# Transformer sandwich on eight cores: the last iterations get their own instruction order, and the closing feed-forward chains of the two blocks are staggered

**Trace summary.** How to read it: one execution, slowest core, us unless ns; L and a number is a source line. 1 busy time by engine, 2 the same in 40 slices (tenths; PEclk the granted TensorE clock), 3 DMA queues, 4 the chain that set the end, 5 groups by cost and what they waited for, 6 DMA issues and landing times.

```text
span 366.6 us, 15370 instructions; the slowest of 8 cores (360.5 to 366.6 us)
## 1 busy us (share of the span) xinstructions
PE 339.9 (93%) x6455; PEld 285.9 (78%) x6455; DVE 247.5 (68%) x585; ACT 216.5 (59%) x463; POOL 157.1 (43%) x237
## 2 busy tenths in 40 slices
PE   7888999999999999999999999999978797879994
PEld 7666888888888888888888888888757565769983
DVE  5649677887787787768877887787552638244265
ACT  2545876687667767766876687678446442521041
POOL 4504554554466336644554654366444300331123
PEclk9999999999999999999999999999998668966599
DMA  6021101022000101010210012100200000000000
GB/s 200 6 52 40 61 4 32 2 62 62 4 2 30 62 14 49 4 32 2 62 61 4 3 33 59 52 12 3 72 2 2 0 4 2 2 0 0 3 0 30
DMA packets 4393, 10.28 MB, mean 28 GB/s; under 512 B 637, under 2 KB 1989, under 8 KB 4326
## 3 DMA queue, kind: packets, MB, share of 16 engines
q1 hardware_dynamic: 3794, 8.94, 7.9%
q10 hardware_dynamic: 532, 0.37, 0.5%
HBM read 9.04 MB, written 0.26 MB: 25 GB/s over the span
## 4 chain that ended last, share of the span: by engine, by line
PE 86%; DVE 5%; issue 4%; ACT 2%; POOL 2%; DVEq 0%; POOLq 0%; ACTq 0%
PE banks L486 12%; PE banks L621 12%; PE banks L457 10%; PE banks L609 9%; PE banks L552 7%; PE banks L567 7%; PE banks L560 6%; PE banks L533 4%; PE banks L505 3%; PE banks L585 3%; PE banks L441 3%; PE banks L576 2%; PE banks L521 2%; DVE scores_masked L1159 2%; PE banks L744 2%
## 5 line engine op out<-in xcount | busy, mean ns | idle before, releaser
L1159 DVE TENSOR_TENSOR scores_masked<-banks,causal 128x1024 f32<-128x1024 f32 x88 | 103.5, 1218 | 27.0 <-PE banks L457 26.7
L1465 POOL TENSOR_TENSOR ln_rstd<-ln_var_eps,minus_half 128x2 f32<-128x2 f32 x22 | 15.4, 701 | 89.3 <-DVE ln_var_eps L1182 89.2
L486 PE MATMUL banks<-scores_masked,v_padded 128*32 128x128 f32 x1408 | 46.6, 284 | 0.6 <-issue 0.3
L621 PE MATMUL banks<-w_ffn,ff_feat 128*128 128x128 f32 x352 | 45.8, 286 | 0.0
L457 PE MATMUL banks<-phi_q_by_parity,phi_k 32*64 32x128 f32 (+1 forms) x1408 | 42.9, 338 | 2.9 <-DVE scores_masked L1159 1.7
L621 PEld LDWEIGHTS banks<-w_ffn,ff_feat 128*128 128x128 f32 x352 | 43.9, 202 | 0.1
L895 ACT ACTIVATE lines_squares<-banks,b_qk 128x256 f32<-128x256 f32 x92 | 36.3, 477 | 10.0 <-PE banks L533 10.0
L486 PEld LDWEIGHTS banks<-scores_masked,v_padded 128*32 128x32 f32 x1408 | 40.0, 114 | 1.9 <-issue 1.0
L971 ACT ACTIVATE ff_feat<-banks,tables_by_feature 128x256 f32<-128x256 f32 x88 | 36.9, 475 | 6.7 <-PE banks L609 5.3
L457 PEld LDWEIGHTS banks<-phi_q_by_parity,phi_k 32*64 32x64 f32 x1408 | 27.7, 133 | 14.6 <-issue 4.5
L912 ACT ACTIVATE phi_q<-banks 128x512 f32<-128x512 f32 x22 | 13.2, 598 | 39.1 <-PE banks L552 39.1
(11 more groups left out here) (152 smaller groups left out, 764.3 us busy)
## 6 DMA issues: line engine op xcount, KB each, us to landing
w_ffn<-packed_w_ffn SPq DMA_DIRECT2D x6, 512.0 KB, 4.3
layer_rows<-packed_layer_rows SPq DMA_DIRECT2D x5, 512.0 KB, 3.8
w_attn<-packed_w_attn SPq DMA_DIRECT2D x5, 256.0 KB, 2.7
x_in_tok<-x SPq DMA_DIRECT2D x4, 128.0 KB, 4.6
q_int<-packed_q_int SPq DMA_DIRECT2D x1, 384.0 KB, 3.4
layer_rows<-packed_layer_rows SPq DMA_DIRECT2D x1, 320.0 KB, 5.7
out<-x_tok SPq DMA_DIRECT2D x2, 128.0 KB, 1.8
layer_rows<-packed_layer_rows ACTq DMA_DIRECT2D x1, 192.0 KB, 5.1
```

Of the source, the lines that this page charges most:

```text
L486: ins = nc.tensor.matmul(attn_bank(f)[to:to + 32, CH * s:CH * s + CH], VP[:, buf, s, 8 * f + 2 * g + par, :], SM[:, f, g, 1 - s, :, par, : ...
L621: ins = nc.tensor.matmul(chunks("W2", t)[:, s, :], Y[:, t % 2, f, CH * s:CH * s + CH], WD[:, l, f, :], start=(f == 0), stop=(f == FT - 1))
L1159: nc.vector.tensor_tensor(SM[:, f, 2 * pair:2 * pair + 2].rearrange("p g s h a i -> p g s (h a i)"), by_chunk_, MASK[:, :, :, :, :].rearra ...
```

**Starting point.**

| | us |
|---|---|
| median of 3 runs | 368.28 (366.84 to 369.0) |
| profiled execution | 368.37 |
| its span on the slowest core (core 5) | 366.6 |
| spans of the other cores | 360.5 to 365.8 |
| PE / PEld / DVE / ACT / POOL busy | 339.9 / 285.9 / 247.5 / 216.5 / 157.1 |

**Task.**

```python
# x: (4, 1024, 128), six layers, 16 heads of 8, features M = 16
def layer(out, l):
    q, k, v = out @ Wq[l] + bq[l], out @ Wk[l] + bk[l], out @ Wv[l] + bv[l]      # by head
    Qp, Kp = favor_phi(q, omega[l]), favor_phi(k, omega[l])  # exp(+-u - |x|^2/2)
    # causal linear attention in chunks of 128 tokens:
    #   num = tril(Qp Kp^T) V + Qp kv_pre ; den = rowsum(tril(Qp Kp^T)) + Qp ksum_pre
    a = (num / (den + 1e-6)) @ Wo[l] + bo[l]
    h1 = layer_norm(out + a, g1[l], be1[l])
    y = relu(h1 @ W1[l] + bf1[l]) @ W2[l] + bf2[l]
    return layer_norm(h1 + y, g2[l], be2[l])

x = x + _layernorm(six_layers(_layernorm(x)))
h = _layernorm(x)
for blk in range(3):            # 128x128 weights, 4-bit with a scale per 16, plus rank-32 LoRA
    y = gelu(_layernorm(qlora(h, 2 * blk)) * ln_gamma[blk] + ln_beta[blk])
    h = qlora(y, 2 * blk + 1) + h
x = x + _layernorm(h)
```

**Modification.** The steady loop now ends with iteration 18, and everything from there on is written out as a list for each engine, with a bank for each step chosen by hand. In it the feed-forward parts and the feature transposes of the last blocks of layer 5 (L0 to L3) are placed between the steps of P0, P1, O0 and O1. Several steps are cut in parts with a wait each: the product of scores and values (`attend_chunks`) by halves, the projections and the first feed-forward product into the part that needs only the rounded operand and a `_low` part that needs the remainder, the second product by pairs of tiles, the state addition by chunks. The closing blocks run with p = 0 ahead of p = 1 instead of in lock-step, with semaphores, statistics buffers and banks of their own for each p. The effective weights are built in banks 0 and 1, `second_weight_rows` and `folded_weights` earlier in the list, and the rows of biases (`add_row`) are spread between the chains. All calls of `keep_warm` behind the steady loop are gone (28 products). The weights of the closing blocks are fetched two tasks earlier. In the steady loop too, the wait of the mask on the product of the task before is relaxed by one task, and the division needs one vector instruction less: its epsilon is added by the scalar copy ahead of it.

```diff
+LAST = 19
+ITERATIONS = range(-1, LAST)
+END = [("AVM", L2, (4, 5)), ("HT", L1, (6,)), ("KT", L3, (7,)), ("T", L2, (4,)), ("SC0", L3, (0, 1, 2, 3)), 
...
-                def attend_chunks(t):
+                def attend_chunks(t, halves=range(2)):
-                    claim(pe, "AVM", t)
-                    pe.wait_ge(scores_masked, 4 * nth(t))
-                    for f in range(2):
+                    for f in halves:
+                        claim(pe, "AVM", t, slice(f, f + 1))
+                        pe.wait_ge(scores_masked, 4 * nth(t) - 2 + 2 * f)
...
+                    pe.wait_ge(xh_ready, fed(t - NBLK))
+                    for n, w in enumerate((WQH, WQL)):
+                        nc.tensor.matmul(half(step, t), w[:, l % 2, col:col + D], XH[:, buf, :], start=(n == 0), stop=False)
+
+                def project_low(t, step, col):
+                    l, buf = t // NBLK, t % 2
                     pe.wait_ge(xl_ready, fed(t - NBLK))
-                    for n, (w, xp) in enumerate(((WQH, XH), (WQH, XL), (WQL, XH))):
-                        ins = nc.tensor.matmul(half(step, t), w[:, l % 2, col:col + D], xp[:, buf, :],
-                                               start=(n == 0), stop=(n == 2))
-                    fill(step, t, ins)
+                    fill(step, t, nc.tensor.matmul(half(step, t), WQH[:, l % 2, col:col + D], XL[:, buf, :],
+                                                   start=False, stop=True))
...
                 def first_product(t, step, tiles):
-                    pe.wait_ge(hf_lo, nth(t))
+                    pe.wait_ge(hf_hi, nth(t))
+                def first_product_low(t, step, tiles):
+                    pe.wait_ge(hf_lo, nth(t))
...
                 def end():     # TensorE
-                    attend_chunks(O1)
+                    attend_chunks(L2, (0,))
+                    attend_chunks(L2, (1,))
+                    attend_state(L2)
+                    h1_by_feature(L1)
+                    keys_by_token(L3)
+                    attention_by_token(L2)
+                    scores(L3, 0)
...
+                    out_projection(L3)
+                    first_product_low(L2, "W1b", (2, 3))
+                    keys_by_token(P0)
+                    first_product(L2, "W1a", (0, 1))
+                    project(P1, "KP", D)
...
+                    attend_chunks(O1, (0,))
+                    key_values(O1)
+                    attend_chunks(O1, (1,))
+                    attend_state(O1)
+                    lora_b_by_rank()
+                    attention_by_token(O1)
                     h1_by_feature(O0)
-                    attend_state(O1)
-                    attention_by_token(O1)
+                    attention_by_feature(O1)
                     first_product(O0, "W1b", (2, 3))
...
-                    lora_weights(4, NW)
-                    keep_warm(2, WEIGHT_ROWS_BANK)
-                    second_product(O1)
...
+                    lora_weights(1)
+                    second_product(O1, "W1b", (2, 3))
+                    second_product(O1, "W1a", (0, 1))
+                    lora_weights(0)
+                    folded_weights()
+                    banks_free(0)
...
-                    keep_warm(7, WEIGHT_ROWS_BANK)
-                    for p in range(OWN):
-                        h_feat(p)
-                    for p in range(OWN):
-                        lora_first(0, p)
-                    pe.wait_ge(wm_ready, 1)
-                    for k in range(QBLK):
...
-                        keep_warm(WARM_LORA[k], WEIGHT_ROWS_BANK)
-                        normed_feat(k, 0)
...
+                    h_feat(0)
+                    add_row(L_1[2], QB[:, 4, :], 0)
+                    lora_first(0, 0)
+                    lora_first(1, 0)
+                    add_row(L_1[2], QB[:, 4, :], 1)
+                    h_feat(1)
+                    normed_feat(0, 0)
+                    lora_first(0, 1)
+                    add_row(L_1[1], QB[:, 2, :], 1)
+                    lora_folded(0, 0)
+                    lora_second(0, 0)
+                    lora_first(1, 1)
+                    lora_first(2, 0)
+                    normed_feat(0, 1)
...
+                    add_second(2, 0)
+                    add_second(0, 1)
+                    normed_feat(2, 1)
+                    add_second(1, 1)
+                    add_second(2, 1)
```

The lists of the other engines are rewritten in the same way. On the vector engine, for instance:

```diff
-                    for k in range(QBLK):
-                        for p in range(OWN):
-                            hidden_statistics(k, p)
-                        for p in range(OWN):
-                            hidden(k, p)
+                    hidden_statistics(0, 0)
+                    first_h(1)
+                    hidden(0, 0)
+                    hidden_statistics(0, 1)
+                    hidden_statistics(1, 0)
+                    hidden(0, 1)
+                    hidden(1, 0)
```

More of the change, by code:

```diff
@@ L29 @@
 WARM_UP = 10
-WARM_LORA = (5, 0, 0)
 LN_EPS = 1e-5
@@ L367, in emptied, with released @@
             wait(eng, drained[banks_of(step, t)[0]], FILL[step, t])
+        def released(eng, bank, held):
+            if held is not None and held[0] in ("SC0", "SC1"):
+                eng.wait_ge(scores_masked, 4 * nth(held[1]) - (3 if held[0] == "SC0" else 1) + bank // 2)
+            elif held is not None and held[0] == "AVM":
+                eng.wait_ge(o_copied, nth(held[1]))
+            elif held is not None and held[0] == "LQK":
+                logits_read(eng, held[1], bank in banks_of("LQK", held[1])[-2:])
+            elif held is not None:
+                emptied(eng, *held)
         def claim(eng, step, t, which=slice(None)):
             for bank, held in list(zip(banks_of(step, t), HELD_BEFORE[step, t]))[which]:
[L372 to L379, removed]
+                released(eng, bank, held)
         def logits_read(eng, t, keys):
@@ L611, in first_product @@
-                    fill(step, t, ins)
[L613 to L618, removed]
+                        for n, w in enumerate((WFH, WFL)):
+                            nc.tensor.matmul(half(step, t, i), w[:, l % 2, 128 * f:128 * f + 128], HFH[:, buf, :],
+                                             start=(i == 0 and n == 0), stop=False, skip_group_check=True)
@@ new lines, in first_product_low, with second_product @@
+                def first_product_low(t, step, tiles):
+                    l, buf = t // NBLK, t % 2
+                    pe.wait_ge(hf_lo, nth(t))
+                    for i, f in enumerate(tiles):
+                        ins = nc.tensor.matmul(half(step, t, i), WFH[:, l % 2, 128 * f:128 * f + 128], HFL[:, buf, :],
+                                               start=False, stop=True, skip_group_check=True)
+                    fill(step, t, ins)
+                def second_product(t, step, tiles):
+                    l, first = t // NBLK, step == "W1b"
+                    if first:
+                        claim(pe, "W2", t)
+                        weights_here(pe, ffn_in, l)
+                    emptied(pe, step, t)
@@ L619, in second_product @@
                     for s in range(CPT):
-                        for f in range(FT):
+                        for f in tiles:
                             ins = nc.tensor.matmul(chunks("W2", t)[:, s, :], Y[:, t % 2, f, CH * s:CH * s + CH],
-                                                   WD[:, l, f, :], start=(f == 0), stop=(f == FT - 1))
-                    fill("W2", t, ins)
+                                                   WD[:, l, f, :], start=(first and s == 0 and f == tiles[0]),
+                                                   stop=(not first and f == tiles[-1]), skip_group_check=True)
@@ L625, in x_by_feature @@
+                    if not first:
+                        fill("W2", t, ins)
                 def x_by_feature(t):
                     if t in INPUTS:
-                        pe.wait_ge(n_out, NORM["in", t + NBLK] + 1)
+                        pe.wait_ge(n_out, t + NBLK + 1)
                         transposes(t, "XD", XN[:, t + NBLK])
@@ L726, in folded_weights @@
                     pe.wait_ge(wr_ready, 1)
+                    for n in range(2):
+                        pe.wait_ge(we_ready[n], 1)
                     for k in range(QBLK - 1):
@@ L730, in folded_weights, with banks_free @@
                     ins.then_inc(wm_full, 1)
+                def banks_free(p):
+                    for bank in range(4 * p, 4 * p + 4):
+                        released(pe, bank, HELD_LAST[bank])
+                    pe.wait_ge(wm_ready, 1)
+                    pe.wait_ge(qb_in, 16)
+                    pe.wait_ge(qbs_ready, 1)
                 def h_feat(p):
-                    pe.wait_ge(n_out, NORM["x1", p] + 1)
+                    pe.wait_ge(o_out[p], NORM["x1"] + 1)
                     for s in range(CPT):
@@ new lines, in end @@
+                    logits(P1)
+                    second_product(L3, "W1b", (2, 3))
+                    x_by_feature(L2)
```

(110 more changed lines are left out.)

520 lines of the change are left out of this document (341 added, 179 removed).

**Forecast.** TensorE at full clock was taken as the limit up to 270 us, gaps and a lower clock from there to 300. Terms of 5 + 3 + 5 + 1 = 14 us took 368.3 to about 354 us, range 346 to 364.

**After the run.** Run time went down by 4.1%.

The changed kernel takes 353.08 us (median of 4 runs, 352.54 to 353.25) against 368.03 us (366.84 to 369.0): ratio 0.9593, 95% interval 0.9562 to 0.9624, 15 us less. In the profiled executions the slowest core went from 366.6 us (core 5) to 351.4 us (core 4), and the spans of the eight cores lie closer together, 348.8 to 351.4 us against 360.5 to 366.6. Of the seven runs of the kernel before that were taken beside the first four experiments, one (407.46 us) had the cores of one die at a lower clock and is left out, and the median of the other six is 367.0 us.

The account below looks back on a forecast made before the run.

Parts of the forecast that it names:

- Gaps of iterations 19 to 23: From 270 to 300 us, 7.1 us pass in TensorE gaps; feed-forward parts of L1 to L3 there remove 5 us.
- Clock of the same stretch: From 290 to 300 us, 8.75 us of half-clock work would take about half at full clock; 3 us counted.
- Earlier release of the closing blocks: End part: transposes of h start earlier, bias rows spread into waits and keep-warm products gone; 5 us off, not 7.85.
- Staggering: Last 20 us: staggering the two closing blocks gives perhaps 1 us more.
- the other side: Closing chains without keep-warm products have gaps, clock falls to 0.50, 9.42 us of work takes nearly twice as long; slower: 0.08.
- The 372 us: Whole kernel's time if closing chains lose the clock and a hand-made order stalls in the middle, winning nothing there.
- that loop unchanged: Steady loop: stays as it is, with no term in the sum.

Follow-up runs that it names:

- the first four experiments: Kernel before with waits filled: 360.09 us; changed kernel with closing blocks in lock-step: 351.33, two waits ahead of bias rows filled: 352.17, bias products over 128 rows: 347.19.

**Why the prediction was right in its time and wrong in how it got there.**

The forecast was 354 us and 353.08 us were measured, 15 us less than before. It was a sum of four terms; the first two hold, the other two do not.

**Gaps of iterations 19 to 23, forecast 5 us: the mechanism holds, the size was about 6.** This is the main cause of the measured gain. In the old order these iterations lack most steps of the two prefix blocks, and TensorE waits for the vector and scalar engines; the new order puts the feed-forward work of the last blocks of layer 5 there. With only these five iterations put back into the old order the kernel took 363.26 us, 10.2 us more than the changed one. With idle products in their waits as well, which keeps the clock up for most of the stretch and leaves the waits without useful work, it took 360.03 us, still 6.95 us more. On the two cores whose clock then stayed at 1.00 the five iterations took 55.6 us, against 49.1 to 50.1 us in the new order at the same clock. So about 6 us of the 10.2 are the waits.

**Clock of the same stretch, forecast 3 us: holds, at 3.2 to about 4.** The difference between the two kernels just named is 3.2 us, and the idle products did not keep the clock up on all cores, so the rest of the 10.2, up to 4 us, goes to the clock as well. The kernel before shows the same effect from another side: with idle products in five of its waits, and nothing taken away, it fell from 367.0 to 360.09 us. The spread of the cores goes with it, 6 us before and 2.6 after: core 5, the slowest of before, had a mean clock of 0.84 from the scores-and-values product of L2 to the second feed-forward product of O1, core 1 had 0.93. The Trainium skill, page "TensorE: Matmul & The Clock Gate", section "Part 1: The HAM clock gate", says that this clock is set by how busy the array has been lately. By that rule filling waits raises the clock, and these two runs agree with it (3.2 and 6.9 us).

**Earlier release of the closing blocks, forecast 5 us because the bias rows would be spread into waits and the keep-warm products were gone: this step failed.** The keep-warm products (3.29 us) are gone, but the bias rows did not go into waits. Before, 6 of the 16 bias products took 1.34 us at the full clock and 10 took 4.56 us at the low one. Now 10 stand in one piece ahead of the transposes of h and take 4.60 us, and the other 6 stand between the steps of the closing chains, 1.15 us for each two. VectorE has the tokens for the transposes ready 6.4 us before they start, against 5.5 us before the change. From the second feed-forward product of O1 to the transposes of h the time went from 14.95 to 12.49 us, a gain of 2.5 us and not 5. Other work moved across this stretch and the clock in it changed; the bias, folded and keep-warm products alone, with the waits between them, went from 10.0 to 7.3 us, which is 2.7 us.

**Staggering, forecast 1 us: this step failed too, and the loss is the one that the prediction named for the other side, by another way.** It said that the closing chains would have gaps without keep-warm products and that the clock would fall to 0.50 in them. The clock was at 0.50, but not through gaps there: it had fallen before the chains, and stayed low from 320 to 330 us while TensorE was busy for 10.00 of 10 us with one-row bias products in between. From the transposes of h to the end the mean clock was 0.69 after and 0.92 before, and this stretch grew from 20.5 to 27.5 us. The price of that clock was measured in two ways. With the bias products contracted over 128 rows instead of one, at the same count and place, the kernel took 347.19 us, 5.9 us less, and the clock was back at 1.00 by 325 us instead of 335 to 338. With idle products in the two waits ahead of the bias rows the cores split: the one whose clock stayed near 1.00 had a span of 343.6 us, the slowest, where it fell, 350.7. Put back into lock-step with its keep-warm products, the kernel took 351.33 us and not more. So the staggered list gained nothing here as it stands; what staggering is worth at the full clock against lock-step was not measured. The 372 us that the prediction gave for a loss stood without a sum, and nothing came near them.

What made up for these losses was not in the sum at all: between the scores-and-values product of O1 and its second feed-forward product the time went from 22.9 to 14.8 us. Several things change there. Four of the six effective weights, which stood ahead of the second product of O0 (3.4 us in the chain of before), were moved behind the second product of O1, where they take 3.1 us, and the products for the weight rows (1.5 us) came from behind it to the front; that is a shift of 1.9 us net and no gain. The keep-warm products there (1.2 us) are gone, and a wait of 2.0 us ahead of the first product of O1 is filled or shortened by reading the rounded operand first. The clock, which from 300 to 334.63 us had a mean of 0.80 before, is 1.00 after. The kernel before with idle products in five waits shows what that can be worth: on the one core where they kept it at 1.00, the same stretch took 19.1 us, 3.8 less. The other shares were read from the trace and not separated by a run. By the four stretches of the two profiled executions the end part and the 1.0 us that the start and the steady loop gave (the prediction had that loop unchanged) come to 4.5 us net; by the run with only iterations 19 to 23 put back they come to 4.2 (367.45 to 363.26 us).

So the time was right to 1 us by luck, because errors cancelled: the closing part was forecast to gain 6 us and lost 4.6 from the second product of O1 on (2.9 without the work that was moved there), while 8.1 us ahead of it were not counted, the iterations 19 to 23 gave 10.2 us instead of 8, and the part ahead of them 1.0.

One thing is open. In the changed kernel the clock falls on all eight cores between 315 and 319 us, behind the products for the effective weights, where TensorE has two waits of 0.7 to 0.8 us. With these filled it stayed up there on seven cores, so the waits have a part in it, but on core 5 it fell without any wait. With the waits unfilled and the bias products over 128 rows, core 7 kept it. The runs show that the one-row products come with a low clock: it does not come back among them, and with the waits filled it fell behind them on seven of eight cores, on core 4 not. With 128 rows it came back and stayed. Whether the rows or the data do this was not separated, and what decides core by core stays open.

**What to carry to other kernels.**

Where a pipeline runs out and its last iterations lose steps, the waits cost twice, once as waits and once as clock: here about 6 and 4 us. Find out which of the two by filling the waits with products that nobody reads; if that alone makes the kernel faster, the clock is part of it, and real work in the same place gives both. Then look at the clock of every core: the fillers may keep it up on some only. Before keep-warm products are removed, look at what follows them: a chain that ran at 1.00 behind them can run at 0.50 without them, and a list that releases it 22 us earlier may end only 15 us earlier.

**What the runs showed of the hardware.**

- A busy TensorE is no guarantee of the full clock. From 320 to 330 us after the change it was busy for 10.00 of 10 us, at 0.50, with bias products over one row in between. With 128 rows (and other data) in the same places the clock was back by 325 us. The Trainium skill, page "TensorE: Matmul & The Clock Gate", section "Part 1: The HAM clock gate", says that activity releases the throttle; here a busy share of 10.00 of 10 did not, so this share of the profile alone does not tell whether the clock will rise.
- The clock can also fall without a wait. With the two waits filled, TensorE of cores 1 and 2 was busy without a break from 315 to 325 us, ran its first ten one-row products in 2.42 us at the full clock, and went to 0.50 at 321.4 us, as the transposes behind them began.
- A product over one row costs TensorE as much time as one over 128 rows: ten of them took 4.60 us with one row and 4.61 us with 128, both at the low clock, 0.46 us each.
- The eight cores run the same list and are granted different clocks. With the two waits filled core 4 had 0.997 over its span and core 5 had 0.971, and they ended 7.1 us apart. A list that keeps the clock only just up is timed by the core that loses it.
